# 16-bit integers and one-product maxima in a quantised layer, and an epsilon carried by the aggregate

### Which function is being tuned?

```python
x = x + jnp.tanh(g_xattn[0]) * _L0_xattn_ref(_layernorm(x), ctx, ctx, ...)  # mLSTM-like attention
x = x + jnp.tanh(g_ffn[0])   * _L0_ffn_ref(_layernorm(x), ...)              # 8 experts, top 2
x = x + jnp.tanh(g_xattn[1]) * _L1_xattn_ref(_layernorm(x), ctx, ...)
x = x + jnp.tanh(g_ffn[1])   * _L1_ffn_ref(_layernorm(x), ...)              # the quantised layer
...                                                                         # L2, L3

def act_qdq(x):                              # 16 bits, one scale for the whole tensor
    scale = jnp.maximum(jnp.max(jnp.abs(x)) / qmax, 1e-12)
    return jnp.clip(jnp.round(x / scale), -qmax - 1.0, qmax) * scale
def fixed_qdq_u16(x):
    return jnp.clip(jnp.round(x * 65536.0), 0.0, 65535.0) / 65536.0
x = act_qdq(x)
up = act_qdq(x @ lpbq_dequant(w_up).T)       # 1024 rows x 384
gate = act_qdq(x @ lpbq_dequant(w_gate).T)
sig = fixed_qdq_u16(jax.nn.sigmoid(gate))
gate = act_qdq(gate * sig)
o = act_qdq(gate * up)
return o @ lpbq_dequant(w_down).T
```

### Which lines change?

- Norms: `stats` gets nine columns instead of six: a third triple with count 0, mean 0 and a sum of squares of epsilon times 128, set once. `bn_aggr` over the three gives the variance with epsilon, and GpSimd's `rsqrt` is the power alone. The buffers now alternate in twos for each of the three epsilons.
- GpSimd: the weight sum leaves the constants and goes behind the root of the fifth `x0_norm`; `sel` leaves `x0_forget` and goes to the end of `scale_rows`.
- Forget gate: the split of `ga` stands ahead of the wait for the transposed maximum; behind it `mst` and the remainder are formed straight from PSUM.
- Maxima: one matmul with `mx` broadcast over 128 columns as the stationary operand and the identity as the moving one puts the row of maxima on every partition; VectorE reduces it there. The scale takes one operation less (`q_step` holds unit / 32767).
- Quantised layer: the gate, `up` and the product are kept as int16, rounded by the conversion; the rounded sigmoid as int32. The work is cut at 512, 1536 and 2560 columns (`CUTS`). VectorE now rounds the gate; GpSimd's `up` takes three passes. In `f1_out` VectorE rounds pieces 0 and 2 itself and ScalarE pieces 1 and 3.

```diff
+CUTS = [(0, 512), (512, 1536), (1536, 2560), (2560, 3072)]
...
-        stats = sb("stats", [P, NB, 6])
+        stats = sb("stats", [P, len(EPS), 2, 9])
...
-        xq, up, gt = carve(phase, ((NB * P,), F32), ((3, NB * P), F32), ((3, NB * P), F32))
+        up, gt, uq_ = carve(phase, ((3, NB * P), F32), ((3, NB * P), F32), ((3 * NB * P,), F16))
+        uq = uq_.bitcast(I16)
+        xq = c[:, :, :].rearrange("p b d -> p (b d)")
...
+        gq = work[:, 0:1536].bitcast(I16)
+        pq = work[:, 1536:3072].bitcast(I16)
...
-                ch.do(pool.tensor_scalar(vr[:, col:col + 1], mv[:, col, 1:2], eps, None, ALU.add))
-                ch.sync()
-                ch.do(pool.tensor_tensor(rstd[:, col:col + 1], vr[:, col:col + 1], mhalf[:, 0:1], ALU.pow),
-                      sem("rstd_ready"))
+                ch.do(pool.tensor_tensor(rstd[:, col:col + 1], mv[:, col, 1:2], mhalf[:, 0:1], ALU.pow), sem("rstd_ready"))
...
                     for k in range(3):
-                        ch.do(pool.tensor_scalar(up[:, k, :], up[:, k, :], col(q_inv, "up"), MAGIC, ALU.mult, ALU.add))
-                        ch.sync()
-                        ch.do(pool.tensor_scalar(up[:, k, :], up[:, k, :], -MAGIC, None, ALU.add), sem("up_whole"))
+                        ch.do(pool.tensor_scalar(uq[:, k * 1024:(k + 1) * 1024], up[:, k, :], col(q_inv, "up"), None, ALU.mult), sem("up_whole"))
...
+                if stage == "x0_norm" and b == HALF:
+                    banks.emptied(pool, "setup", 0, "gate_w")
+                    ch.do(pool.tensor_tensor(wifT[:, 1, :], wifT[:, 1, :], wifT[:, 2, :], ALU.add), sem("w_kv_ready"))
...
-                    u = banks.take(pe, stage, 0, "t")
-                    banks.fill(tr(u[0:n, 0:P], mx[:, 0:n], ident[:, :]), stage, 0, "t")
-                    pe.wait_ge(sem("m1_ready"), i)
                     u = banks.take(pe, stage, 0, "b")
-                    banks.fill(one(u[:, 0:n], ones[0:n, :], m1b[0:n, 0:n]), stage, 0, "b")
+                    for j in range(n):
+                        last = one(u[:, j * P:(j + 1) * P], bc(mx[:, j:j + 1], [P, P]), ident[:, :])
+                    banks.fill(last, stage, 0, "b")
...
+                    for k, (lo, hi) in enumerate(CUTS):
+                        act_.wait_ge(sem("gate_whole"), k + 1)
+                        ch.do(A(sgf[:, lo:hi], gq[:, lo:hi], ACT.Sigmoid, scale=col(q_scale, "gate")))
+                        ch.sync()
+                        ch.do(A(sig32[:, lo:hi], sgf[:, lo:hi], ACT.Copy, scale=65536.0), sem("sig_rounded"))
                 elif stage == "f1_prod":
                     act_.wait_ge(sem("scale_prod"), 1)
-                    for k in range(3):
-                        ch.do(A(gt[:, k, :], gt[:, k, :], ACT.Identity, bias=magic[:, :], scale=col(q_inv, "prod")), sem("prod_rounded"))
+                    for lo, hi in CUTS:
+                        ch.do(A(pq[:, lo:hi], gtf[:, lo:hi], ACT.Copy, scale=col(q_inv, "prod")), sem("prod_rounded"))
...
+            def global_max(stage, n):
+                u = get(stage, 0, "b")[:, 0:n * P].rearrange("p (c q) -> p c q", c=n)
+                ch.do(v.tensor_reduce(gmax[:, 0:n], u, AX.X, ALU.max), free_of(stage, 0, "b"))
+                dve.wait_ge(*free_of(stage, 0, "b"))
+            def scale_of(name, n, signal):
+                s_, un, st_, iv = (col(t_, name, n) for t_ in (q_scale, q_unit, q_step, q_inv))
+                ch.do(ts(s_, gmax[:, 0:n], st_[:, 0:1], 1e-12, ALU.mult, ALU.max))
+                ch.sync()
                 ch.do(v.reciprocal(iv, s_))
                 ch.sync()
                 ch.do(tt(iv, iv, un, ALU.mult), signal)
...
+                    s2 = ga[:, :, :].rearrange("p b h -> p (b h)")
+                    ch.do(v.tensor_copy(ast[:, :, 0], s2))
+                    ch.sync()
+                    ch.do(tt(s2, s2, ast[:, :, 0], ALU.subtract))
+                    rest(s2, ast, 0, None)
+                    u = get(stage, 0, "m")[:, 0:NB * H0]
+                    s2 = mm[:, :, :].rearrange("p b h -> p (b h)")
+                    ch.do(ts(mst[:, :, 3], u, -1.0, None, ALU.mult))
+                    ch.sync()
+                    ch.do(stt(s2, u, -1.0, mst[:, :, 3], ALU.mult, ALU.subtract))
+                    ch.do(tt(gb[:, :, :], cs[:, :, :], u.rearrange("p (b h) -> p b h", b=NB), ALU.add), free_of(stage, 0, "m"))
+                    rest(s2, mst, 3, sem("am_ready"))
...
+                    for k, (lo, hi) in enumerate(CUTS):
+                        ch.do(ts(gq[:, lo:hi], gtf[:, lo:hi], col(q_inv, "gate"), None, ALU.mult), sem("gate_whole"))
...
+                        dve.wait_ge(sem("sig_rounded"), k + 1)
+                        ch.do(stt(gtf[:, lo:hi], sig32[:, lo:hi], 65535.0, gq[:, lo:hi], ALU.min, ALU.mult))
+                        ch.sync()
+                        ch.do(v.tensor_reduce(part[:, 0, k:k + 1], gtf[:, lo:hi], AX.X, ALU.max, apply_absolute_value=True))
...
+                        dve.wait_ge(sem("prod_rounded"), k + 1)
+                        dve.wait_ge(sem("up_whole"), (hi + 1023) // 1024)
+                        ch.do(tt(sgf[:, lo:hi], pq[:, lo:hi], uq[:, lo:hi], ALU.mult))
+                        ch.sync()
+                        ch.do(v.tensor_reduce(part[:, 0, k:k + 1], sgf[:, lo:hi], AX.X, ALU.max, apply_absolute_value=True))
...
+                        if g % 2:
+                            dve.wait_ge(sem("out_rounded"), g // 2 + 1)
+                        else:
+                            ch.do(ts(o, o, col(q_inv, "out"), MAGIC, ALU.mult, ALU.add))
                             ch.sync()
+                        ch.do(ts(o, o, -MAGIC, None, ALU.add), sem("o_ready"))
```

155 lines of the change are left out of this document (61 added, 94 removed), and 4 rows, old and new, of the table UNITS.

### Where does the old version spend its time?

One profiled execution on the slowest core, in us unless ns is written; L12 is line 12 of the kernel. 1 busy time (PEld: TensorE's weight loads), 2 busy tenths in 40 slices (PEclk: granted clock), 3 DMA queues, 4 the chain that ended last, 5 costly groups with the idle time before them and its releaser, 6 DMA issues.

```text
span 485.1 us, 11566 instructions
## 1 busy us (share of the span) xinstructions
PE 398.4 (82%) x4212; PEld 255.9 (53%) x4212; DVE 379.5 (78%) x1061; ACT 318.1 (66%) x664; POOL 259.6 (54%) x415
## 2 busy tenths in 40 slices
PE   2747877699999886026999999999999999999996
PEld 1634444456576532005656676666565666667442
DVE  4756987987989967877967787988988878877842
ACT  2248887655554367633898878867558558999660
POOL 3654889836667794912746432144885756312200
PEclk9999997799999999555999999999999999999998
DMA  6950000470000000000000000000000000000001
GB/s 181 260 45 13 3 1 1 131 201 2 2 1 1 1 1 1 0 0 0 2 3 1 3 1 3 3 2 3 1 1 2 1 0 3 2 3 3 1 13 32
DMA packets 26003, 11.30 MB, mean 23 GB/s; under 512 B 16358, under 2 KB 22876, under 8 KB 25948
## 3 DMA queue, kind: packets, MB, share of 16 engines
q1 hardware_dynamic: 25948, 10.56, 8.8%
HBM read 10.03 MB, written 0.52 MB: 22 GB/s over the span
## 4 chain that ended last, share of the span: by engine, by line
PE 46%; DVE 25%; ACT 12%; POOL 8%; issue 6%; SPq 1%; DMA 1%; DVEq 0%; ACTq 0%
PE psum L721 13%; PE psum L907 6%; PE psum L892 3%; PE psum L894 3%; PE psum L893 3%; POOL work L670 3%; ACT phase L1286 3%; ACT phase L1113 2%; PE psum L998 2%; PE psum L728 2%; POOL rstd L576 2%; DVE stats L1325 2%; PE psum L1088 2%; PE psum L1040 2%; DVE work L1603 2%
## 5 line engine op out<-in xcount | busy, mean ns | idle before, releaser
L670 POOL TENSOR_TENSOR work<-work 128x512 f16<-128x512 f32 x64 | 74.3, 1184 | 37.4 <-ACT work L1174 37.4
L574 POOL TENSOR_SCALAR vr<-mv 128x1 f32<-128x1 f32 x88 | 19.6, 222 | 87.3 <-DVE mv L1327 86.1
L1711 DVE TENSOR_REDUCE qs<-psum 128x4 f16<-128x512 f32 x96 | 59.6, 688 | 7.8 <-PE psum L998 7.5
L1113 ACT ACTIVATE phase<-psum 128x1024 f16<-128x1024 f16 (+2 forms) x60 | 50.7, 867 | 12.5 <-PE psum L721 5.3
L576 POOL TENSOR_TENSOR rstd<-vr,mhalf 128x1 f32<-128x1 f32 x88 | 50.6, 575 | 7.3
L1227 ACT ACTIVATE work<-psum 128x512 f32<-128x512 f32 x64 | 37.3, 595 | 25.0 <-PE psum L894 22.3
L1174 ACT ACTIVATE work<-work 128x512 f16<-128x512 f32 x64 | 37.7, 627 | 23.6 <-DVE work L1603 17.0
L1286 ACT ACTIVATE phase<-psum 128x512 f32<-128x512 f32 x96 | 49.7, 615 | 1.7 <-PE psum L721 1.6
L907 PE MATMUL psum<-wout,work 128*128 128x128 f16 x768 | 49.0, 222 | 0.8 <-POOL work L670 0.8
L892 PE MATMUL psum<-zTh,split 128*128 128x512 f16 x128 | 49.4, 386 | 0.2 <-POOL zTl L675 0.2
L893 PE MATMUL psum<-zTl,split 128*128 128x512 f16 x128 | 49.3, 385 | 0.0
(11 more groups left out here) (338 smaller groups left out, 981.2 us busy)
## 6 DMA issues: line engine op xcount, KB each, us to landing
stage_f<-in_L_ffn_W_in SPq DMA_DIRECT2D x1, 2048.0 KB, 9.9
stage_f<-in_L_ffn_w SPq DMA_DIRECT2D x1, 2048.0 KB, 9.6
x<-in_x SPq DMA_DIRECT2D x1, 512.0 KB, 4.1
c<-in_ctx SPq DMA_DIRECT2D x1, 512.0 KB, 5.4
w<-in_L_ffn_W SPq DMA_DIRECT2D x2, 256.0 KB
out<-x SPq DMA_DIRECT2D x8, 64.0 KB, 1.6
phase<-in_L_ffn_w_up SPq DMA_DIRECT2D x1, 192.0 KB
phase<-in_L_ffn_w_gate SPq DMA_DIRECT2D x1, 192.0 KB
```

The source lines that it names most:

```text
L670: ch.do(pool.tensor_tensor(hidl[:, n % 2, k, :], act[:, n % 2, k, :], hidh[:, n % 2, k, :], ALU.subtract), sem("hid_low"))
L1113: ch.do(A(out, view(u), ACT.Copy), banks.freed(stage, b, name))
L1711: ch.do(v.tensor_reduce(groups(qs[:, b, :, 3 * DA:3 * DA + 1], 4)[:, j], u, AX.X, ALU.max, negate=True), free_of(stage, b, f"s{j}"))
```

### How long did it take before?

| | us |
|---|---|
| median of 3 runs | 487.75 (486.81 to 490.71) |
| profiled execution, its time | 487.12 |
| its span, first to last instruction | 485.1 |
| TensorE busy | 398.4 (82%) |
| VectorE busy | 379.5 (78%) |
| ScalarE busy | 318.1 (66%) |
| GpSimd busy | 259.6 (54%) |

### Faster or slower?

The kernel now needs 3.3% less time.

The changed kernel takes **471.84 us** (median of 4 runs, 471.4 to 473.72), the kernel before 488.6 us in the same comparison (486.81 to 490.71): ratio 0.967, 95% interval 0.963 to 0.971, faster. On another chip it took 473.35 us against 486.3 (0.972, 0.969 to 0.975). The forecast was 471.0 with 465 to 477.

The account below looks back on a forecast made before the run. No engine was always busy, so the prediction followed the chain of work ending last, in the quantised layer serial over VectorE, ScalarE and maxima. Gains of 2.8 + 3.0 + 1.8 + 2.2 + 5.5 + 0.4 + 0.4 = 16.1 from 487.1 gave 471.0 us, range 465 to 477.

Parts of the forecast that it names:

- start: Weight sum moved behind the fifth statistics, so `z` and the first gate matmul come earlier: gain 2.8 us, bounds 1.5 and 3.6.
- forget gate: Split of `ga` ahead of the maximum's wait and `sel` built later: gain 3.0 us, bounds 1.5 and 3.4.
- norms: Epsilon add dropped from each norm, eight places on the chain behind the start: gain 1.8 us, bounds 0 and 3.
- maxima: Two TensorE steps become one fp32 product, with fewer small operations, at four maxima: gain 2.2 us, bounds 1.0 and 3.0.
- gate: Quantised gate stage, 17.0 us, shortened to 11.5 by int16 passes: gain 5.5 us, bounds 3.7 and 6.5.
- product and output: Smaller first cut in the product, half the output's rounding moved to VectorE: gain 0.4 us each.
- one lengthening of each kind: Quantised gate: allowance for VectorE operations slowed beside GpSimd, 0.3 + 0.7 us, making the stage 11.5.
- rival A: Quantised gate: VectorE and GpSimd passes alternate whole, stage 13.3 us, 1.8 more than taken, total 472.8; chance 0.12.
- Rival B: First attention takes back half or all of the 5.8 us from start and forget gate: 473.9 or 476.8; chance 0.13.
- Rival C: Product stage: two 16-bit sources run at double rate, its four products lose 1.6 us, total 469.4; chance 0.08.
- Rival D: GpSimd's int16 conversion of `up` delays the product stage; passes of 12.9 us would give 492 us; chance 0.03.
- E: No change to speak of: several terms fail at once, total 482.4 us; chance 0.06, together with anything unseen.

Follow-up runs that it names:

- maxima_undone: The changed kernel with the maxima in two steps as before (transpose, reduce, copy, product with ones, four scale operations): 474.03 us against 486.56 for the kernel before.
- up_on_scalar: The changed kernel with `up` rounded to int16 by ScalarE instead of GpSimd: 469.71 us against 486.3 for the kernel before.
- start_only: The kernel before with only the weight sum moved behind the fifth root of the first norm: 485.87 us against 486.56.
- forget_only: The kernel before with only the new order of the splits and `sel` built later: 483.65 us against 486.56.
- changed_again: The changed kernel, unedited, run again on another chip: 473.35 us against 486.3 for the kernel before.
- sel_only: The kernel before with only `sel` moved behind the scaling of rows, splits in the old order: one run, 484.84 us against 484.29.
- sel_back: The changed kernel with `sel` built in the forget gate's stage again, new split order kept: 474.9 us against 473.35 for the changed kernel.
- up_late: The changed kernel with GpSimd rounding `up` only behind VectorE's four int16 passes: one run, 470.1 us against 484.29 for the kernel before.
- warm_gap: The changed kernel with six unused matmuls added in TensorE's idle time behind the gates: 472.85 us against 473.35 for the changed kernel.
- warm_bridge: The changed kernel with warm_gap's six matmuls, two ahead of the scan wait and four ahead of the splits wait: 473.27 us against 473.35.

### Why was the prediction right, and where it was not?

The total came out 0.8 us beside the median. The terms of the sum, as the two profiles and the experiments show them (us):

| term | predicted | measured | where |
|---|---|---|---|
| start | 2.8 | 2.65 | cumulated sum, 26.24 to 23.59; weight sum 1.4, shorter roots 1.2 |
| forget gate | 3.0 | 2.77 | 8.09 to 5.32; `sel` 2.1, order 0.7 |
| norms | 1.8 | 1.4 | 0.4, 0.3, 0.1 and 0.6 behind the start |
| maxima | 2.2 | 2.06 | maxima_undone |
| gate | 5.5 | 4.8 | 17.0 to 12.2 |
| product and output | 0.8 | 0.7 | 8.6 to 8.3, 4.5 to 4.1 |
| sum | 16.1 | 14.4 | |
| first attention | 0 | -0.8 | TensorE at half speed for longer, in this execution |
| end | 0 | 1.7 | granted clock, not the edit |

- **Start.** Right: `z` at 8.03 (forecast near 8). The first gate matmul came at 11.97 instead of 11.3, since the weights landed late and their sum started at 11.61; in later runs of the same code they landed by 9.8, and the sum starts at 10.5 to 10.7, right behind the fifth root. The gain up to the last gate matmul is 2.6 either way (23.37 to 20.73, and 22.3 to 19.7).
- **Forget gate.** Right in size, the first stack transpose at 28.91 (forecast near 28.5). `sel` is three quarters of it; the prediction did not part the two, and the order alone, beside GpSimd, would have been worth 0.1.
- **Norms.** Behind the start four stretches paid, 1.4 us together, where I took 1.8 of the 2.4 for eight places: a little large, inside its bounds. The five shorter roots of the start, which the prediction counted with the weight sum, made 1.2.
- **Maxima.** From the end of VectorE's reduce to ScalarE's start 1.85 us (207.67 to 209.52) where I forecast 1.65; the product took 0.79 at the low clock, 0.7 was taken. Product and output gain 0.5 each, not 0.7; the input's more than taken.
- **Gate.** This is the mis-sized term. The step "Taken: one lengthening of each kind, 0.3 + 0.7" priced GpSimd beside VectorE at 1.0; up_on_scalar shows 1.9. Without GpSimd the stage would be 10.28, near the 10.55 that I worked out for VectorE alone, so the prices taken from f32 rows held for int16 and int32 operands (ScalarE 0.72 for 512 and 1.13 for 1024, VectorE's products 0.68 and 1.22). Of rival A the hold-up was there, but not in turns of whole passes: three passes of GpSimd, 3.00 us each at the least, don't fit between four of VectorE that are done in 3.84. So 12.2 lies between 11.5 and its 13.3.
- **Product and output.** Right, 8.29 and 4.14.
- **Rival B** asked whether the early gain is taken back in the first attention. In part it was, 0.6 to 0.9 us in start_only, forget_only and changed, but not by GpSimd's roots: TensorE ran at half speed until 5.2 to 5.8 us behind the first stack transpose there. In changed_again, the same code as changed, and in sel_only it was 2.8 and 3.4 us, and nothing was lost.
- **Rival C** falls: the products of two 16-bit sources take 1.22 for 1024, as f32 ones. The Trainium skill, "VectorE: DVE Perf Modes", section "What auto-detection actually checks", asks for every tensor to be 16-bit, and here the result is f32; the rows agree with it. **Rival D** falls: GpSimd's passes take 3.0 to 3.5 us each, under the 5.9 from which they would count. **E** fell with the sum.
- What no rival of mine had is the end: 1.7 us of the profile's 15.4, and perhaps some of the median's 16.8, are a stretch at full clock that the kernel gets in some executions and not in others. On the second chip the kernel gained 13.0 us, less than the 14.4 of the measured terms. The profile there (changed_again) loses nothing in the attention and gains nothing at the end, but 1.5 us are lost behind the quantised layer, where the granted clock is 0.50 from 280 to 283 us (1.00 in changed). So the total was hit more closely than its terms deserve: the gate and the norms 1.1 too large, the attention's loss left out, the end's luck on top.

The Trainium skill, "SBUF — State Buffer", section "Who interferes with whom", calls the port pair that VectorE shares with GpSimd an exclusive lock: casts and one-source operations in their two-port modes hold it for the whole instruction, operations with two SBUF inputs contend with what GpSimd reads, and reduces never contend on trn2. The turns in sel_back and the reduces at 0.69 and 1.22 in every kernel agree. That the lock is always whole is not what the rows of the gate show: there VectorE's four passes are done in 3.84 us, and in the changed kernel the products of 1024 run beside GpSimd's passes (185.07 to 194.93) and take 1.22 as ever. Where page and rows differ, the rows hold.

### What carries over to other kernels?

Before giving GpSimd some work "beside" VectorE, look for one-source and two-source operations of VectorE on the path in that time, and don't price the overlap at next to nothing: the small operations of the forget gate took strict turns, and `sel` cost 2.1 us; the long passes of the gate did not, and `up` cost 1.9, where full turns would have made 2.75. ScalarE did the same work here at no cost to the path. Before an edit gets a gain at the start, look when its inputs landed in both profiles: here the landing moved by 1.1 to 1.7 us between executions. TensorE ran at half speed up to 31 to 37 us in the executions without added matmuls, so an early gain may come back smaller, and the next late thing may be a small DMA. Where executions differ by 2 us through the granted clock alone, cut both profiles at equal instructions and compare stretches at full clock, before an edit gets the credit.

### What did the runs show of the hardware that I had not expected?

- GpSimd's three passes from f32 to int16 take 2.84 to 3.39 us each in up_late and 3.00 to 3.50 in changed, for 1024 columns; f32 to f32 took 1.12 with VectorE idle. Its price alone is not shown.
- The same eight matmuls at the end take 3.70, 5.40 or 6.47 us in different executions, by a granted clock of 1.00, about 0.7 or 0.5, with the same code from the last norm on.
- The moment at which TensorE's matmuls get fast differs by 2.8 us, measured from the first stack transpose, between two executions of the same kernel (5.6 in changed, 2.8 in changed_again).
- A raise of TensorE's speed that six matmuls had brought was gone by 26.4 us in warm_gap, after a stretch in which TensorE was busy for 0.67 of 2 us, and held in warm_bridge, where it was busy for 1.52 of the same 2 us.
